# Fenwick attention with a gated FFN: x1 of sequence 0 transposed and copied at another place in the order, first scores in another order

## The diff under test

In ScalarE's order, in `begin` and in the slots, `transposed_x1` of sequence 0 comes ahead of `variance2` of sequence 1. In TensorE's slot, `transpose_x1` of sequence 0 comes ahead of `values` of sequence 1 and the wait before it; in `end` both engines had that already for the pairs named there (TensorE for `seventh`, ScalarE for `eighth`). In TensorE's `begin`, the second `copy_queries` comes ahead of the second `queries`, two calls of `keep_clock` (of 3 and of 5 matmuls) go, the first sequence's scores begin with chunk 1, and `transpose_ffn_weights` comes behind them.

```diff
 # ScalarE, begin
                 normalize_x1(first, 0)
+                transposed_x1(first, 0)
                 variance2(first, 1)
-                transposed_x1(first, 0)
                 exponentials(second, 0)
 # ScalarE, slot
                 normalize_x1(b, 0)
+                transposed_x1(b, 0)
                 variance2(b, 1)
-                transposed_x1(b, 0)
                 exponentials(f, 0)
 # TensorE, begin
                 keys(first, 1)
+                copy_queries(1)
                 queries(first, 1)
-                copy_queries(1)
-                transpose_ffn_weights()
-                keep_clock(free, 3)
                 pe.wait_ge(k_ready, nth(first, 1))
                 values(first, 0)
-                keep_clock(free, 5)
                 pe.wait_ge(pool_const, 7)
+                scores(first, 0, 1, 1)
                 scores(first, 0, 2, 0)
                 scores(first, 0, 0, 3)
-                scores(first, 0, 1, 1)
+                transpose_ffn_weights()
                 pe.wait_ge(v_ready, nth(first, 0))
                 values(first, 1)
 # TensorE, slot
+                transpose_x1(c, 0)
                 pe.wait_ge(k_ready, nth(b, 1))
                 values(b, 1)
-                transpose_x1(c, 0)
                 ffn_keys(c, 0)
```

## The computation

```python
x = x + layernorm(attention(layernorm(x)))
x = x + layernorm(ffn(layernorm(x)))
# attention: softmax(mask(q @ k.T * DH ** -0.5)) @ v, then @ W_proj + b_proj
# ffn: x_prev is x shifted by one token
xr = mu_r * x + (1.0 - mu_r) * x_prev
xk = mu_k * x + (1.0 - mu_k) * x_prev
out = sigmoid(xr @ W_r) * (square(relu(xk @ W_k)) @ W_v)
```

## Where the time went without the edit

| | before |
|---|---|
| median of 3 runs | 313.38 us (313.33 to 313.4) |
| profiled execution | 313.47 us |
| its span | 311.7 us |
| TensorE (PE) busy | 289.0 us, 93% |
| VectorE (DVE) busy | 272.1 us, 87% |
| GpSimd (POOL) busy | 224.2 us, 72% |
| ScalarE (ACT) busy | 218.8 us, 70% |
| chain that ended last: PE / ACT / DVE / POOL | 57% / 29% / 5% / 4% |

### Profiler output for the unedited kernel

One profiled execution on the slowest core, in us unless ns is written; L12 is line 12 of the kernel. 1 busy time (PEld: TensorE's weight loads), 2 busy tenths in 40 slices (PEclk: granted clock), 3 DMA queues, 4 the chain that ended last, 5 costly groups with the idle time before them and its releaser, 6 DMA issues.

```text
span 311.7 us, 6646 instructions
## 1 busy us (share of the span) xinstructions
PE 289.0 (93%) x2213; PEld 225.5 (72%) x2213; DVE 272.1 (87%) x743; ACT 218.8 (70%) x610; POOL 224.2 (72%) x330
## 2 busy tenths in 40 slices
PE   7789999899998999899989999899989999999980
PEld 7456796488857795688749785789658884898770
DVE  5895999989998999989998999899998989697165
ACT  1341725986889679985898678966998578829870
POOL 5363595489966998499857997599839995484631
PEclk9999999999999999999999999999999999999996
DMA  6120030000130003100310013000110011000003
GB/s 168 72 99 1 2 135 3 0 1 2 74 130 0 4 7 130 67 0 0 135 67 0 0 67 124 11 0 0 67 67 0 0 67 67 2 0 2 2 1 135
DMA packets 7218, 13.33 MB, mean 43 GB/s; under 512 B 1312, under 2 KB 2080, under 8 KB 7200
## 3 DMA queue, kind: packets, MB, share of 16 engines
q1 hardware_dynamic: 5216, 8.85, 8.1%
q10 hardware_dynamic: 1984, 4.26, 3.7%
HBM read 4.72 MB, written 4.19 MB: 29 GB/s over the span
## 4 chain that ended last, share of the span: by engine, by line
PE 57%; ACT 29%; DVE 5%; POOL 4%; issue 2%; DMA 1%; DVEq 0%; POOLq 0%; ACTq 0%
PE at_ps L1029 21%; ACT yn L845 5%; ACT xn L854 5%; PE xk_ps L991 5%; ACT xn L767 4%; PE ff_ps L1085 4%; PE q_ps L997 4%; PE sc_ps L1022 4%; ACT un L767 3%; ACT prob L801 3%; PE at_ps L968 3%; PE xk_ps L1002 3%; POOL ln_rstd L401 3%; PE xk_ps L986 2%; PE at_ps L1054 2%; DVE x L642 2%
## 5 line engine op out<-in xcount | busy, mean ns | idle before, releaser
L241 POOL TENSOR_TENSOR pv<-probT,v_sb 128x512 f32<-128x512 f32 (+3 forms) x118 | 98.1, 873 | 6.0 <-ACT probT L805 5.8
L591 DVE SCALAR_TENSOR_TENSOR qk<-q_ps,b_col,k_sb 128x256 f32<-128x256 f32 (+6 forms) x178 | 95.0, 609 | 2.3 <-PE q_ps L997 0.8
L1029 PEld LDWEIGHTS at_ps<-ident,pv 128*128 128x128 f32 x640 | 72.5, 141 | 18.2 <-issue 14.2
L1029 PE MATMUL at_ps<-ident,pv 128*128 128x128 f32 x640 | 79.3, 273 | 0.1
L231 DVE TENSOR_TENSOR pv<-sc_ps,v_sb 128x512 f32<-128x512 f32 (+3 forms) x74 | 43.2, 647 | 0.0
L393 POOL TENSOR_TENSOR ln_rstd<-ln_var,minus_half 128x4 f32<-128x4 f32 x16 | 16.1, 1009 | 33.2 <-ACT xn L854 33.2
L1013 PE MATMUL sc_ps<-qk,head_sum 128*32 128x512 f32 (+1 forms) x384 | 37.8, 526 | 0.0
L420 POOL TENSOR_TENSOR prob<-prob,inv 128x640 f32<-128x640 f32 x16 | 20.5, 1291 | 16.1 <-DVE inv L611 16.1
L854 ACT ACTIVATE xn<-x,negm_c 128x128 f32<-128x128 f32 x64 | 24.9, 391 | 6.9 <-DVE x L642 6.9
L330 POOL TENSOR_TENSOR ln_rstd<-ln_veps,minus_half 128x4 f32<-128x4 f32 (+1 forms) x23 | 27.7, 1204 | 1.8
L845 ACT ACTIVATE yn<-at_ps,eps_share 128x128 f32<-128x128 f32 x64 | 22.6, 364 | 8.8 <-PE at_ps L1054 8.8
(11 more groups left out here) (116 smaller groups left out, 605.2 us busy)
## 6 DMA issues: line engine op xcount, KB each, us to landing
x_sb<-in_L_attn_x SPq DMA_DIRECT2D x16, 256.0 KB, 3.0
x_res<-x_sb ACTq DMA_DIRECT2D x8, 512.0 KB, 2.9
out<-o_sb SPq DMA_DIRECT2D x7, 512.0 KB, 2.8
out<-o_sb SPq DMA_DIRECT2D x2, 256.0 KB, 2.3
w_qkv<-in_L_attn_W_qkv SPq DMA_DIRECT2D x1, 192.0 KB, 4.5
w_proj<-in_L_attn_W_proj SPq DMA_DIRECT2D x1, 64.0 KB, 4.8
bp_all<-in_L_attn_b_proj ACTq DMA_DIRECT2D x1, 64.0 KB, 5.6
w_ffn<-in_L_ffn_W_r SPq DMA_DIRECT2D x1, 64.0 KB, 4.5
```

What stands on the lines that cost most here:

```text
L241: last = nc.gpsimd.tensor_tensor(pv[s][:, n, js:js + blocks, :].rearrange("p j (h d) -> p (j h) d", d=DH), probT[s][:, w, jt * H:(jt + blo ...
L591: last = nc.vector.scalar_tensor_tensor(qk[s][:, n, jt, pt], source[:, jt, pt], b_col[:, 0:1], k_sb[s][:, js, ps], ALU.add, ALU.mult)
L1029: done = nc.tensor.matmul(at_ps[s][:, jt, :], pv[s][:, m, js, :], ident2[:, P - a:2 * P - a], start=opens and jt == 0, stop=closes and jt ...
```

## On the chip

| | before | after |
|---|---|---|
| median of 11 runs | 313.33 us (313.26 to 313.4) | 312.58 us (312.52 to 312.66) |
| span of the profiled execution | 311.7 us | 310.9 us |
| TensorE busy | 289.0 us | 286.3 us |
| ScalarE busy | 218.8 us | 218.4 us |
| chain that ended last: PE / ACT / DVE / POOL | 57% / 29% / 5% / 4% | 71% / 20% / 3% / 2% |

What follows compares the result with a forecast made beforehand. TensorE was taken to set the pace at the start, ScalarE the end of each slot. The sum was 313.4 - 2.5 + 2.6 = 313.5 us, 8 in 10 between 312.7 and 314.4 us.

Steps and rivals of the forecast that it cites:

- TensorE sets the pace at the start: Start: first scores stand on the chain until 27.50 us; TensorE waits 0.85 us, then fillers take 0.67 and 1.12 us.
- 2.5 us of this remain: Start: removing the wait and both filler groups gains 2.64 us, of which 2.5 is kept after small gaps.
- the copy of x1, put ahead of the variance, makes ScalarE's first exponential 0.37 us late: Slots: variance starts 0.85 us late, the copy's 0.48 us leaves its old place, so the exponential comes 0.37 us late.
- ScalarE runs on without a break: Slots: ScalarE works unbroken into the squared relu, nothing absorbs the delay; seven slots lose 7 x 0.37 = 2.6 us.
- The strongest way to slower: Slots: later variance delays GpSimd's scale, ScalarE stalls 0.15 us more a slot: 314.5 us; slower by over 0.2%: 0.26.

## Review

### Why the prediction named both effects and missed the time

The change is two edits with opposite signs, and the runs take them apart. The new order of TensorE at the start, alone, brings the kernel from 313.42 to 310.46 us, a gain of 2.96 us. The earlier place of x1's transposes and copy, alone, brings it to 315.58 us, a loss of 2.16 us. 2.96 - 2.16 = 0.80 us, and both together measured 0.75 us (313.33 to 312.58). That is the cause of the outcome: a gain once at the start, of which the seven later passages (one in `begin`, six slots) give back three quarters.

- **That TensorE sets the pace at the start, held up by a wait of 0.85 us for ScalarE's copy of the queries and by two groups of fillers (matmuls that only keep the clock up): right.** With the two groups alone left out the kernel took 311.66 us, 1.76 us less; their rows on the chain of waits were 0.67 + 1.12 = 1.79 us. The other 1.20 us of the 2.96 (1.10 in the traces) come from the order: the second copy of the queries now runs ahead of the second queries, so that values and scores no longer stand behind ScalarE's copy and the weights' transposes that wait for it.
- **That 2.5 us of this remain: the first step that failed, by size.** The forecast added 0.85 + 0.67 + 1.12 = 2.64 us and took 0.14 off for small gaps. There are none: the chain of after runs from the copy of the queries to the end of the scores without a wait, and two steps that got other neighbours are shorter on it, the weights' transposes by 0.04 and the second values by 0.20 us. The trace gives 2.89 us, the run 2.96.
- **That the copy of x1, put ahead of the variance, makes ScalarE's first exponential 0.37 us late: right.** From the end of the scores to that exponential the slot took 2.28 us and now takes 2.65.
- **That ScalarE runs on without a break, so that nothing absorbs this and the loss is 7 x 0.37 = 2.6 us: the second step that failed.** There was a small break: in the old trace the second exponential waited for VectorE and started 0.04 us after its input was ready; in the new one the input is ready 0.39 us ahead of it (161.74 against 162.13). From the first exponential to the next normalization ScalarE takes 1.73 instead of 1.79 us; that the break is where most of the 0.06 went is a reading of the trace, not tried. Five slots grew from about 34.16 to 34.49 us, and the first only by 0.22, as it had lasted 34.27 us before. The whole loss is 2.16 us, 0.31 a passage.
- **The strongest way to slower, a stall of ScalarE on GpSimd's scale for sequence 1: it didn't come.** That scale was ready at 162.48 us, 0.27 us ahead of the normalization that needs it (162.75), and ScalarE shows no idle time between the copy and that normalization.

Both errors push the same way: 0.46 us too little gain and 0.44 us too much loss. Together they are 0.90 of the 0.92 us between the forecast of 313.5 and the measured 312.58 us, and the range reached only 0.8 us below the forecast. The run times alone place the two terms roughly: the 95% intervals of their ratios leave a gain of 2.4 to 3.5 us and a loss of 1.6 to 2.7 us. The traces place them closer, with 2.89 us at the start and 1.84 us over the six slots.

What makes the loss: in the old order ScalarE's variance for sequence 1, whose input VectorE has ready 0.23 us after the end of TensorE's scores, ran while TensorE still worked at the values and the transposes. In the new order the copy of x1 stands ahead of the variance, and it needs the transposes, which end 0.60 us after the scores. So ScalarE sits idle 1.15 us ahead of the copy, where it had been idle 0.76 us ahead of the variance. The variance's input was ready at 158.56 us, 0.43 us before the copy started, and the variance didn't pass the copy. The Trainium skill says the same of the queue (PSUM — Partial Sum Buffer, section "Engine vs sequencer instructions": "ScalarE/VectorE/GpSimdE queues are strict FIFO"), and the trace agrees. The run that settles it has the changed kernel with ScalarE's order alone put back, TensorE still transposing early: 310.52 us, as fast as with the new start alone (310.46).

### What to carry to other kernels

On an engine that works in order, put first the step whose input comes first. Here an earlier producer on another engine was worth nothing while the consumer's engine had other work ready, and putting the consumer ahead of that work turned it into idle time, 0.31 us in each of seven passages. A loss in the loop counts by its passages and a gain at the start once, so ask of each hunk of a change how often it is paid, and take the hunks apart: leaving out ScalarE's hunk gives 310.52 instead of 312.58 us. Where two terms nearly cancel, the range must hold the error of both.

### What the runs showed of the hardware

Four transposes of 128x128 placed right behind the scores are done about 0.6 us after them (158.30 + 0.66 = 158.96, scores until 158.37), and ScalarE starts 0.03 us later.

The four matmuls of one call of `values` (128x128, eight passes in the trace) took 0.89 us on the chain behind the weights' transposes and 1.09 us behind the scores. The step ahead doesn't decide this alone: behind the queries the same work took 0.89 us at 17.63 us and 1.08 us at 35.23 us of the new trace. In the two short cases the first weight load starts ahead of the first matmul (21.02 against 21.12, 17.04 against 17.47 us), in the two long ones at the same time (24.06 in the old trace, 35.15 in the new). That this makes the 0.2 us fits these rows and was not tried.
